# Value products of eight heads in one step, and the opening of the second attention inside the rounds of the logits

## The chip, the cores and the metric
The kernel runs on one core of one Trainium2 chip. The metric is the device time of one execution in microseconds (us), and of several executions the median. The engines are TensorE (PE), VectorE (DVE), ScalarE (ACT), GpSimd (POOL), and SyncE (SP), whose queue issues most transfers.

## The reference
Two transformer layers on 32 batches of 256 tokens of width 128. The change lies in the second layer and in the routing ahead of it:

```python
xn = layernorm(x)
# attention, 16 heads of 8
q, k, v = split(xn @ Wqkv_w.T + Wqkv_b)
scores = (q @ k.T / sqrt(8)) * exp(-|distance_decay| * |i - j|)
attn = softmax(scores) @ v @ out_w.T + out_b
# experts: 8, of which each token takes the two with the largest logits
logits = xn @ wg.T + bg
out = sum over the two: (silu(g) * u) @ Wdown[e].T * weight      # hidden size 512
x = x + attn + out
```

The first layer is an additive attention and a feed-forward part with blockwise FP4 rounding; the change does not touch its steps.

## The kernel before
The program is a row of blocks, each of which ends on all engines before the next begins: the first layer (to about 481 us in the profile), the routing block (481 to 565), and the main block (565 to the end).

**The routing block** has eight rounds of four batches. In a round DVE normalises the rows of four batches (`norms`), PE transposes them (L1032), ACT copies the transposed rows to `xnR` and the plain ones to `y` (L1015, L1016), PE multiplies `xnR` by the router's weights, 8 columns each (L1039), and DVE adds the bias (`logits`, L1068). The rounds are a loop. After them DVE alone works out the slot of each token among its experts' rows and a table of 144 expert tiles.

**The main block** starts with the opening: DVE, ACT zero the stacks `qst`, `kst` and the columns beside the values `va`; PE transposes the first batch (`nT`), makes its queries and keys (`qk`, L1438) and values (`v`, L1442); ACT and DVE split `qk` into three bf16 parts (`split_a`, `rest_a`, `split_b`, `rest_b`); SP sends the parts to DRAM (`parts_home`, L1337) and loads them back stacked (`stack`, twelve transfers, L1345). Meanwhile POOL scatters the rows of all tokens to the experts' places in DRAM (`moe_x_rows`, L1833 and L1852): 64 scatters for each token's first expert, then 72 more. SP waits for all of them (`scattered`) before it loads the first expert rows `xr` and weights `wst` (`first_loads`), and PE waits for those before the first batch with experts (`first_tiles`).

Then come 32 batches of 16 slots each, one slot per head. In a slot PE makes the scores of that head (L1519), transposes those of the head two slots back (`turn`, L1481), does the attention steps that `SLOT_OPS` puts there, and the expert steps of `TILE_OPS`. DVE multiplies the scores by the decay and takes the row maximum (L1757), ACT or POOL subtracts from it (L1589, L1814), ACT takes the exponential after the transpose into a buffer `pt` (L1583). The batches are of three kinds: 7 without experts (`FIRST`, 0 to 6), 23 with six expert tiles each (`MOE`, 7 to 29), and 2 last ones (`LAST_ONES`), in which DVE also adds the experts' rows back (`add_slot_rows`). Batches 1 to 6 and 8 to 29 are loops of two batches a pass; the jump back at the end of a pass is the loop's back edge.

The attention steps share one PSUM bank, `misc`, and hand it on in a fixed order by the counts `misc_full` and `misc_free`:
- `pv`: the value products of four heads (L1489), each head in 32 columns of the array; ACT copies the result to `ot` (L1563).
- `oT`: two transposes of `ot` (L1504); DVE divides by the sum (`normalise`, L1695 reciprocal and L1697 product) into `at`.
- `aT`: transposes of `at` (L1506), copied by ACT; `pr`: the output projection (L1508), added to `x` by DVE (L1704).
- `nT`, `qk`, `v`: the same as in the opening, for the batches to come. `BEFORE` names the steps that belong to the batch before.

The expert steps are `gu`, the gate and up products of a tile (L1459), in slots 0, 3, 5, 8, 10, 12, and `yx`, its down product and the transpose of a later tile's rows (L1466, L1472), in slots 4, 6, 9, 11, 13, 15. After a `yx` DVE copies both results (`yx_copy`, L1713 and L1714). The `gu` of slots 5, 10 and 12 wait for the copies of the slot just before. In DVE's program of a slot `normalise` stands ahead of `yx_copy`, and both ahead of L1757; the two products `hidden` (L1677, L1679) follow it.

## Time and profile before

| | us |
|---|---|
| median of 3 runs | 1724.79 (1723.2 to 1730.83) |
| the profiled execution | 1722.21 |
| its span, first to last instruction | 1720.4 |
| PE busy | 1402.4 (82%) |
| DVE busy | 1258.9 (73%) |
| POOL busy | 879.5 (51%) |
| ACT busy | 730.4 (42%) |

A busy share is a mean over stages with different limits. The mean granted clock of TensorE is 0.9 of full speed; it is low (0.5) from the end of the first layer until the main block is under way.

### The profile page before, as it was taken

To read this page: it belongs to the slowest core of one execution; us is meant where nothing else is said; L and a number is where in the kernel's file an instruction comes from. 1 tells how busy PE (TensorE), PEld (TensorE's weight loads), DVE (VectorE), ACT (ScalarE), POOL (GpSimd) and SP (SyncE) were. 2 spreads that over 40 slices of the span, in tenths; PEclk is the share of its full clock that TensorE was granted. 3 is DMA by queue.
4 is the path that set the end of the run, shared out by engine and by line. 5 is a ranking of instruction groups with operands and counts; after the bars stand their busy time and mean duration, and the time that the engine had idled before them with its cause. 6 is when DMAs were issued, how large, how long until landed. Compare 5 with 4: busy or idle time off the path is not lost.

```text
span 1720.4 us, 41466 instructions
## 1 busy us (share of the span) xinstructions
PE 1402.4 (82%) x10969; PEld 1129.6 (66%) x10970; DVE 1258.9 (73%) x4102; ACT 730.4 (42%) x1472; POOL 879.5 (51%) x1235
## 2 busy tenths in 40 slices
PE   8882666665664388889999999999999999999976
PEld 5671444443463255568888888888888888888854
DVE  5747999999847477777667777776776677767757
ACT  2212333333232288884444444444444444444445
POOL 0002666666610677635555555555555555555545
PEclk9777788878755599999999999999999999999988
DMA  6000000000030355465566655556666555555666
GB/s 216 1 1 0 1 0 0 0 0 0 1 83 0 79 98 99 96 119 142 130 133 140 141 131 128 134 137 130 132 132 147 125 137 128 136 137 127 138 160 215
DMA packets 145909, 165.85 MB, mean 96 GB/s; under 512 B 16304, under 2 KB 95984, under 8 KB 145680
## 3 DMA queue, kind: packets, MB, share of 16 engines
q1 hardware_dynamic: 137040, 146.72, 37.5%
q0 software_dynamic: 8768, 18.11, 3.8%
q14 instruction: 78, 0.64, 0.2%
q8 instruction: 23, 0.38, 0.1%
HBM read 128.83 MB, written 35.94 MB: 96 GB/s over the span
## 4 chain that ended last, share of the span: by engine, by line
PE 45%; DVE 9%; issue 6%; ACT 3%; DMA 2%; DVEq 1%; SPq 1%; POOL 0%; ACTq 0%; POOLq 0%
PE bank L1459 15%; PE bank L1481 8%; PE bank L1489 6%; PE bank L1466 5%; PE bank L1519 5%; DVE sc L1757 3%; PE bank L1438 2%; DVE hh L1677 2%; ACT sc L1589 1%; ACT pt L1583 1%; PE bank L1504 1%; PE bank L1442 1%; PE bank L1508 1%; DMA wdm<-moe_slot_rows 1%; DMA kst<-qk_parts 1%
## 5 line engine op out<-in xcount | busy, mean ns | idle before, releaser
L1814 POOL TENSOR_SCALAR sc<-sc,rmx 128x256 f32<-128x256 f32 x768 | 384.9, 512 | 409.3 <-DVE rmx L1757 407.0
L1757 DVE CUSTOM_DVE_ANT_0 sc<-bank,decay 128x256 f32<-128x256 f32 x1024 | 386.5, 419 | 263.5 <-PE bank L1519 261.2
L1583 ACT ACTIVATE pt<-bank 128x512 f32<-128x512 f32 x512 | 305.0, 596 | 251.0 <-PE bank L1481 240.7
L1481 PE MATMUL bank<-ident,sc 128*128 128x128 f32 x2048 | 317.0, 276 | 7.3 <-POOL sc L1814 5.2
L1459 PE MATMUL bank<-yx,wst 128*128 128x128 f32 x2208 | 276.1, 278 | 5.6 <-DVE yx L1714 5.6
L1459 PEld LDWEIGHTS bank<-yx,wst 128*128 128x128 f32 x2208 | 258.9, 192 | 24.0 <-DVE yx L1713 10.2
L1481 PEld LDWEIGHTS bank<-ident,sc 128*128 128x128 f32 x2048 | 242.7, 142 | 25.7 <-ACT pt L1583 7.6
L1519 PE MATMUL bank<-kst,qst 96*128 96x256 bf16 x1024 | 200.7, 278 | 26.4 <-DMA kst<-qk_parts 15.7
L867 PE MATMUL bank<-wgu,f_xqT 128*128 128x352 f32 x256 | 114.8, 607 | 85.9 <-DVE f_hq L686 84.9
L1578 ACT ACTIVATE hh<-bank 128x512 f32<-128x512 f32 x138 | 82.5, 598 | 235.3 <-PE bank L1459 235.3
L1466 PE MATMUL bank<-wdm,hh 128*128 x1104 | 150.5, 279 | 9.0 <-issue 9.0
L1829 POOL DMA_INDIRECT moe_slot_rows<-yx,xr x138 | 140.0, 1015 | 29.0 <-issue 25.8
L1466 PEld LDWEIGHTS bank<-wdm,hh 128*128 128x128 f32 x1104 | 133.9, 191 | 24.1 <-issue 24.1
L1489 PE MATMUL bank<-pt,va 128*32 128x256 f32 x2048 | 139.1, 389 | 9.0 <-ACT nT L1563 3.8
L1833 POOL DMA_INDIRECT moe_x_rows<-y,slot x128 | 124.4, 972 | 42.4 <-issue 42.1
L867 PEld LDWEIGHTS bank<-wgu,f_xqT 128*128 128x128 f32 x256 | 61.4, 252 | 123.0 <-issue 109.7
L1519 PEld LDWEIGHTS bank<-kst,qst 96*128 96x128 bf16 x1024 | 93.4, 100 | 72.7 <-DVE rmx L1757 25.2
L1589 ACT ACTIVATE sc<-sc,rmx 128x256 f32<-128x256 f32 x200 | 94.9, 503 | 43.7 <-DVE rmx L1757 43.1
L814 ACT ACTIVATE f_sg<-bank 128x704 f32<-128x704 f32 x32 | 24.3, 758 | 192.9 <-PE bank L867 192.9
L1679 DVE SCALAR_TENSOR_TENSOR hh<-hh,bank 128x512 f32<-128x512 f32 x138 | 94.8, 687 | 4.8
L639 POOL TENSOR_TENSOR f_x<-f_x 128x512 f32<-128x512 f32 x16 | 27.2, 1702 | 132.6 <-DVE f_x L634 132.6
L1677 DVE SCALAR_TENSOR_TENSOR hh<-hh,bank 128x512 f32<-128x512 f32 x138 | 94.2, 683 | 0.0
(272 smaller groups left out, 2185.8 us busy)
## 6 DMA issues: line engine op xcount, KB each, us to landing
wst<-in_w_gate_t_dram SPq DMA_DIRECT2D x141, 256.0 KB, 2.9
wst<-in_w_up_t_dram SPq DMA_DIRECT2D x141, 256.0 KB, 3.6
qk_parts<-qkp SPq DMA_DIRECT2D x32, 384.0 KB
qst<-qk_parts SPq DMA_DIRECT2D x192, 64.0 KB
kst<-qk_parts SPq DMA_DIRECT2D x192, 64.0 KB
xr<-moe_x_rows SPq DMA_DIRECT2D x144, 65.0 KB, 3.2
xT<-in_h_t_dram SPq DMA_DIRECT2D x8, 512.0 KB, 8.7
y<-moe_slot_rows SPq DMA_DIRECT2D x8, 512.0 KB, 16.9
```

What stands on the lines that cost most here:

```text
L867: mm = pe.matmul(bank[2 * g + k][:, 0:FI], xqT[j][:, k * P:(k + 1) * P], wgu[:, g * FI:(g + 1) * FI], start=True, stop=True)
L1459: mm = pe.matmul(b[:, c * P:(c + 1) * P], wst[i % NW][:, o:o + P], yx[(i - 2) % NY][:, D:2 * D], start=True, stop=True)
L1466: mm = pe.matmul(G_BANK[:, 0:D], hh[i % 2][:, c * P:(c + 1) * P], wdm[:, bass.ds(col + c * D, D)], start=(c == 0), stop=(c == HC - 1))
L1481: mm = pe.transpose(T_BANK[u % 2][:, c * S + i * P:c * S + (i + 1) * P], sc[u % 4][:, i * S + c * P:i * S + (c + 1) * P], ident[:, :])
L1489: mm = pe.matmul(misc[i * VW:(i + 1) * VW, 0:S], va[j][:, (c * H1 + g * HG + i) * VW:(c * H1 + g * HG + i + 1) * VW], pt[(g % 2) * HG + i] ...
L1519: mm = pe.matmul(S_BANK[s % 2][:, i * S:(i + 1) * S], qst[j][:, s * S + i * P:s * S + (i + 1) * P], kst[j][:, s * S:(s + 1) * S], start=Tr ...
L1583: act.activation(pt[u % (2 * HG)][:, :], T_BANK[u % 2][:, :], ACT.Exp, scale=-1.0).then_inc(exped, 1)
L1677: dve.scalar_tensor_tensor(hh[i % 2][:, :], hh[i % 2][:, :], 1.0, g_bank(i, j)[:, :], ALU.add, ALU.mult).then_inc(h_half, 1)
L1757: ins = dve.tensor_tensor_reduce(sc[s % 4][:, i * S:(i + 1) * S], S_BANK[s % 2][:, i * S:(i + 1) * S], decay[:, i * S:(i + 1) * S], 1.0, - ...
L1814: pool.tensor_scalar(sc[s % 4][:, i * S:(i + 1) * S], sc[s % 4][:, i * S:(i + 1) * S], -1.0, rmx[:, q:q + 1], ALU.mult, ALU.add).then_inc( ...
L1829: pool.indirect_dma_start(slot_rows[:, :], bass.IndirectOffsetOnAxis(ap=xr[j][i][:, D:D + 1].bitcast(U32), axis=0), yx[i % NY][:, 0:D], No ...
L1833: pool.indirect_dma_start(x_rows[:, :], bass.IndirectOffsetOnAxis(ap=slot[:, t:t + 1], axis=0), y[:, t * RW:(t + 1) * RW], None).then_inc( ...
```

## The change
Two things change, and what makes room for them.

1. The value products take eight heads a step instead of four: `pv0` and `pv1` instead of `pv0` to `pv3`, at slots 10 and 2; the output is 512 columns of `misc`, ACT copies 512, `oT` does four transposes (slots 14 and 4), and `normalise` does one reciprocal of 16 columns and two products. `pr` moves to slot 8 and `aT` to slot 6. The buffers `pt` grow from 8 to 10.
2. The opening goes into the rounds of the logits. The rounds are written out instead of looped; in round 0 PE makes the queries and keys of batches 0 and 1 and the values of both from `xnR`; the splits and sums stand in rounds 0 to 5; POOL zeroes the stacks; SP sends and loads the first stack in the routing block. The logits of a round go to one bank, and DVE adds the bias once per round.

For room, `qst`, `kst` and `va` take the memory of `xT` and `lk` of the first layer, and three of the eight chunks `rows1` of the end take that of the expert weights `wst`; SP then waits for the last loads of `wst` before it loads them.

```diff
+        HALF = H1 * S // 2
+        qst = [wide[0:KZ, j * HALF:(j + 1) * HALF].bitcast(BF16) for j in range(2)]
+        kst = [wide[0:KZ, (2 + j) * HALF:(3 + j) * HALF].bitcast(BF16) for j in range(2)]
+        va = spans
...
+                sp.wait_ge(stack_zeroed, 4)
+                send_parts(sp, 0, 0)
+                load_stack(sp, 0, 0)
...
+                for st in (*qst, *kst):
+                    pool.memset(st.bitcast(F32), 0.0).then_inc(stack_zeroed, 1)
...
+                for r in range(RDS):
...
+                            mm = pe.matmul(bank[4][:, o:o + NE], xnR[j][:, k * P:(k + 1) * P], wgt[:, :],
                                            start=True, stop=True)
-                        mm.then_inc(lg_ready, 1)
+                    mm.then_inc(lg_ready, 1)
+                    if r == 0:
+                        for j, b in ((0, 7), (1, 5)):
+                            for k in range(2):
+                                mm = pe.matmul(bank[b][:, k * S:(k + 1) * S], wqkv[:, k * D:(k + 1) * D], xnR[j][:, :],
+                                               start=True, stop=True)
+                            mm.then_inc(misc_full, 1)
+                        for k in range(4):
+                            mm = pe.matmul(bank[6][:, k * D:(k + 1) * D], xnR[k // 2][:, k % 2 * P:(k % 2 + 1) * P],
+                                           wqkv[:, 2 * D:3 * D], start=True, stop=True)
+                        mm.then_inc(misc_full, 1)
...
+                for r in range(RDS):
+                    if r < RDS - 1:
+                        norms(r + 1)
+                    logits(r)
+                    if r == 0:
+                        qk_out(0)
+                    if r == 1:
+                        rest_a(0)
+                    if r == 2:
+                        rest_b(0)
+                        qk_out(1)
+                        v_out()
+                    if r == 5:
+                        rest_a(1)
...
-        SLOT_OPS = {2: ["pv3"], 3: ["v"], 4: ["oT3"], 5: ["aT"], 6: ["pv0"], 7: ["pr"], 8: ["oT0"], 9: ["nT"],
-                    10: ["pv1"], 11: ["oT1"], 12: ["qk"], 14: ["pv2"], 15: ["oT2"]}
-        OPENING = ("nT", "qk", "v", "nT", "qk")
-        BEFORE = ("pv3", "oT3", "aT", "pr")
+        SLOT_OPS = {2: ["pv1"], 3: ["v"], 4: ["oT1"], 6: ["aT"], 8: ["pr"], 9: ["nT"], 10: ["pv0"], 12: ["qk"], 14: ["oT0"]}
+        OPENING = ("qk", "qk", "v")
+        BEFORE = ("pv1", "oT1", "aT", "pr")
...
+                    pe.wait_ge(exped, m * UNITS + (g + 1) * HP + EARLY)
+                    for a in range(2):
+                        for c in range(2):
+                            for i in range(HG):
+                                u = g * HP + a * HG + i
+                                mm = pe.matmul(misc[i * VW:(i + 1) * VW, a * S:(a + 1) * S],
+                                               va[j][:, (c * H1 + u) * VW:(c * H1 + u + 1) * VW],
+                                               pt[PT[u]][:, c * S:(c + 1) * S], start=(c == 0), stop=(c == 1))
...
-                    act.activation(dst[:, :], misc[:, 0:S], ACT.Copy).then_inc(misc_free, 1)
+                    act.activation(dst[:, :], misc[:, 0:2 * S if op[:2] == "pv" else S], ACT.Copy).then_inc(misc_free, 1)
...
+                    dve.reciprocal(rz[:, :], misc[:, :].rearrange("p (x w) -> p x w", w=VW)[:, :, HD1]).then_inc(rz_done, 1)
+                    dve.wait_ge(rz_done, m * 2 + i + 1)
+                    for k in range(QT):
...
+                        ins = dve.tensor_tensor(v, o[:, :, k, :, 0:HD1], z[:, :, k, :].unsqueeze(3).broadcast_to((P, 2, HG, HD1)),
+                                                ALU.mult)
```

The order of the instructions shows the moves at three places. The line numbers of the changed kernel are its own: L1608 there is L1519 before, L1566 is L1481, L1576 is L1489, L1544 is L1459, L1590 is L1504 and L1595 is L1506.

PE in round 0 of the changed kernel; before, the rounds are a loop of the first two rows alone:

```order
L1094 MATMUL bank<-ident,xnR_in 128x128 x8
L1103 MATMUL bank<-wgt,xnR 128x8 x8
L1109 MATMUL bank<-xnR,wqkv 128x256 x4
L1113 MATMUL bank<-wqkv,xnR 128x128 x4
L1094 MATMUL bank<-ident,xnR_in 128x128 x8
```

Eight projections (matmuls in the program's count) now stand between the thin products of round 0 and the transposes of round 1.

PE in slots 5 and 6 of a batch with experts, before (slot 5 from its turn on: `aT`, `gu`; slot 6: scores, turn, `pv0`):

```order
L1481 MATMUL bank<-ident,sc 128x128 x4
L1497 REGISTER_ALU
L1506 MATMUL bank<-ident,at 128x128 x2
L1450 REGISTER_ALU
L1459 MATMUL bank<-yx,wst 128x128 x8
L1517 REGISTER_ALU
L1519 MATMUL bank<-kst,qst 128x256 x2
L1481 MATMUL bank<-ident,sc 128x128 x2
L1479 REGISTER_ALU
L1481 MATMUL bank<-ident,sc 128x128 x2
L1497 REGISTER_ALU
L1489 MATMUL bank<-pt,va 32x256 x8
```

And of the change, the same two slots:

```order
L1608 MATMUL bank<-wide 128x256 x2
L1566 MATMUL bank<-ident,sc 128x128 x4
L1535 REGISTER_ALU
L1544 MATMUL bank<-yx,wst 128x128 x8
L1606 REGISTER_ALU
L1608 MATMUL bank<-wide 128x256 x2
L1566 MATMUL bank<-ident,sc 128x128 x2
L1564 REGISTER_ALU
L1566 MATMUL bank<-ident,sc 128x128 x2
L1583 REGISTER_ALU
L1595 MATMUL bank<-ident,at 128x128 x2
```

`aT` stands one slot later, behind the `gu` of slot 5 instead of ahead of it, and `pv0` is no longer in slot 6.

DVE between the two batches of a loop pass, before (end of slot 15 and start of the next slot 0; L1757 is the decay and maximum, L1684 `rest_a`, L1713 the copy of `yx`, L1695 and L1697 the division). At the end of a pass the same rows follow, with the jump behind L1684:

```order
L1757 ISA rmx 128x1
L1683 REGISTER_ALU
L1684 TENSOR_TENSOR qk<-qk,qkp 128x512
L1694 REGISTER_ALU
L1695 RECIPROCAL rz<-bank 128x8
L1696 REGISTER_ALU
L1697 TENSOR_TENSOR at<-bank,rz 128x2x32
L1709 REGISTER_ALU
L1713 COPY yx<-bank 128x128
L1714 TENSOR_SCALAR yx<-bank,xr_5 128x128
L1752 ISA
L1753 REGISTER_ALU
```

Of the change (L1834 is the decay and maximum, L1770 and L1774 the division, L1759 `rest_a`, L1790 the copy of `yx`):

```order
L1770 RECIPROCAL rz<-bank 128x16
L1771 ISA
L1774 TENSOR_TENSOR at<-bank,rz 128x64 x2
L1829 REGISTER_ALU
L1834 ISA sc,rmx<-bank,decay 128x256
L1834 ISA rmx 128x1
L1834 ISA sc,rmx<-bank,decay 128x256
L1834 ISA rmx 128x1
L1758 REGISTER_ALU
L1759 TENSOR_TENSOR qk<-qk,qkp 128x512
L1786 REGISTER_ALU
L1790 COPY yx<-bank 128x128
```

The division of slot 15's transposes stood behind the end of the batch, in slot 0; that of slot 14's now stands ahead of slot 15's multiply, and slot 0 begins with the copy of `yx`.

## Rows read from the trace of the kernel before

**Rows 1.** Stretches: length, busy us (instructions) of PE, PEld, DVE, ACT, POOL, PE clock, DMA share, GB/s

```profile
590.00:765.00 175.00, 143.08 (x1251) 101.76 (x1252) 132.75 (x602) 145.23 (x326) 116.34 (x129) 0.96 0.54 99
765.00:1645.00 880.00, 838.68 (x7671) 723.58 (x7673) 619.81 (x2393) 375.75 (x693) 488.79 (x868) 1.00 0.59 135
```

**Rows 2.** Waits of PE, 800 to 1640: total us, times, longest us

```profile
PE bank L1506 <- DVE at L1697: 13.3, 21, 0.6
PE bank L1438 <- DVE at L1697: 9.6, 22, 0.4
PE bank L1466 <- issue: 8.6, 23, 0.5
```

**Rows 3.** Timeline of PE, batches with experts: start, us, engine, line, operation

```profile
990.69 0.38 PE L1519 MATMUL bank<-kst,qst 96*128 96x256 bf16 x2
...
1000.62 1.07 PE L1489 MATMUL bank<-pt,va 128*32 128x256 f32 x16
1001.62 0.39 PE L1519 MATMUL bank<-kst,qst 96*128 96x256 bf16 x2
...
1007.86 0.44 PE L1506 MATMUL bank<-ident,at 128*128 128x128 f32 x2 [0.63 <-DVE at L1697]
1008.55 2.02 PE L1459 MATMUL bank<-yx,wst 128*128 128x128 f32 x16 [0.26 <-DVE yx L1714]
...
1010.64 0.60 PE L1481 MATMUL bank<-ident,sc 128*128 128x128 f32 x4
1011.17 1.07 PE L1489 MATMUL bank<-pt,va 128*32 128x256 f32 x16
...
1024.89 0.60 PE L1481 MATMUL bank<-ident,sc 128*128 128x128 f32 x4
1025.92 1.13 PE L1438 MATMUL bank<-nT,wqkv 128*128 128x256 f32 x4 [0.43 <-DVE at L1697]
...
1028.68 0.38 PE L1519 MATMUL bank<-kst,qst 96*128 96x256 bf16 x2
...
1039.20 1.07 PE L1489 MATMUL bank<-pt,va 128*32 128x256 f32 x16
```

**Rows 4.** Timeline of DVE, slot 5 and behind a back edge

```profile
1007.58 0.22 DVE L1697 TENSOR_TENSOR at<-bank,rz 128x64 f32<-128x64 f32 x1
...
1036.30 0.21 DVE L1695 RECIPROCAL rz<-bank 128x8 f32<-128x8 f32 x1 [2.09 <-issue]
```

**Rows 5.** Timeline of POOL: first scatter, the break between the halves, last scatter

```profile
567.17 1.21 POOL L1833 DMA_INDIRECT moe_x_rows<-y,slot  x1 [0.18 <-issue]
...
650.74 0.78 POOL L1845 COPY xr<-pad_id 128x1 int32<-128x1 int32 x6 [1.93 <-DMA moe_x_rows<-y,slot]
...
746.75 0.96 POOL L1852 DMA_INDIRECT moe_x_rows<-hh,padrow_i  x1 [0.30 <-issue]
```

**Rows 6.** Timeline of SP's queue and PE at the first batch with experts

```profile
755.75 0.37 SPq L1324 DMA_DIRECT2D xr<-moe_x_rows  x1
...
758.49 0.33 SPq L1324 DMA_DIRECT2D xr<-moe_x_rows  x1
...
768.34 1.95 PE L1459 MATMUL bank<-yx,wst 128*128 128x128 f32 x16
```

**Rows 7.** The page's DMA issues: KB each, us to landing

```profile
xr<-moe_x_rows SPq DMA_DIRECT2D x144, 65.0 KB, 3.2
```

**Rows 8.** Timeline of PE at the start of the main block

```profile
569.57 2.07 PE L1438 MATMUL bank<-nT,wqkv 128*128 128x256 f32 x4 [0.91 <-ACT nT L1563]
...
593.88 1.03 PE L1519 MATMUL bank<-kst,qst 96*128 96x256 bf16 x4 [15.68 <-DMA kst<-qk_parts]
```

**Rows 9.** Timeline of PE in one round of the logits

```profile
504.93 1.95 PE L1032 MATMUL bank<-ident,xnR_in 128*128 128x128 f32 x8
506.67 3.42 PE L1039 MATMUL bank<-wgt,xnR 128*128 128x8 f32 x16
509.94 1.95 PE L1032 MATMUL bank<-ident,xnR_in 128*128 128x128 f32 x8
```

More of the change, by code:

```diff
@@ L99, in build @@
         padrow_i = sb("padrow_i", [P, NE], U32)
+        PAIRS = [(0, 0), (0, 1), (0, 2), (1, 0), (1, 1), (2, 0)]
+        KZ = 96
+        VW = 32
+        wide = sb("wide", [P, TOK])
+        spans = [sb(f"span{j}", [P, 2 * BANK]) for j in range(2)]
+        qk = sb("qk", [P, 2 * S])
+        qkp = sb("qkp", [P, 3 * 2 * S], BF16)
+        assert 4 * H1 * S // 2 == TOK and 2 * H1 * VW == 2 * BANK
         until_l1 = ExitStack()
@@ L184, in build @@
         mask = sba("mask", [P, H0])
-        lk = [sba(f"lk{j}", [P, 2 * BANK]) for j in range(2)]
+        lk = spans
         s_all = sba("s_all", [P, NT * 2 * H0])
@@ L1187, in build @@
         NM = len(MISC_OPS)
+        BEFORE_0 = (*BEFORE, "v")
         AHEAD = {"nT": 2, "qk": 2, "v": 1}
@@ L1198, in use @@
             if isinstance(n, int) and n == 0:
-                return len(OPENING) + [o for o in MISC_OPS if o not in BEFORE].index(op)
-            first = len(OPENING) - len(BEFORE) + n * NM
+                return len(OPENING) + [o for o in MISC_OPS if o not in BEFORE_0].index(op)
+            first = len(OPENING) - len(BEFORE_0) + n * NM
             if not isinstance(n, int) or n < NB - 2:
@@ L1389, in body @@
                                 sp.wait_ge(y_out[(FREE + k) % 2][i], (MB + 1 - k) // 2 * 16)
-                        sp.wait_ge(n_copied, NB)
+                        sp.wait_ge(n_copied, NB - 2)
+                        for i in range(NW):
+                            sp.wait_ge(w_in[i], (MB * TPB // NW + 1) * 32)
                         for k in range(2):
@@ L1524, in body @@
                         for op in SLOT_OPS.get(s, []):
-                            if unused(n, op):
+                            if unused(n, op) or first and op in BEFORE_0:
                                 continue
@@ L1626, in _ @@
                     exp(NB, s)
-                for op in ("pv3", "aT"):
+                for op in ("pv1", "aT"):
                     evacuate(op, use(NB, op))
@@ L1737, in body @@
                             m = n if s else n - 1
-                            if first and (s == 0 or op in BEFORE):
+                            if first and (s == 0 or op in BEFORE_0):
                                 continue
```

202 lines of the change are left out of this document (97 added, 105 removed).

## Prediction, made before the changed kernel ran

> **What bounds the kernel now.** I read the page first (span, slices of the clock), then the stretches, then who TensorE (PE) waits for, then the order of events around the steps that move. The stretch 765 to 1645 holds the 23 batches with experts, half of the time: PE is busy 838.7 of its 880 us at full clock (1.00), VectorE (DVE) 620, so PE sets the pace there [rows 1]. Its 41 us without work are mostly three waits: 13.3 for `at` ahead of the transposes `aT`, 9.6 for `at` ahead of `qk`, 8.6 of its own issue ahead of a down product [rows 2]. In 590 to 765 (seven batches without experts) no engine is full: PE 143, DVE 133, ScalarE (ACT) 145 of 175 [rows 1]. But another worker runs beside it: GpSimd (POOL) scatters rows from 567.17 to 747.7, one at a time, and after the last has landed the queue of SyncE (SP) loads the first expert rows at 755.75 [rows 5, 6]. The first expert product starts at 768.34 [rows 6]. Ahead of all this lie eight rounds of logits at 5.01 us each [rows 9] and the opening, at whose end PE has idled 15.68 us for `kst` [rows 8].
>
> **The change part by part.** The profiled execution took 1722.2 us (span 1720.4), against a median of 1724.8; sums are made against the profile.
>
> 1. *The rounds (before the main block).* They are PE's: 1.95 of transposes and 3.42 of 16 thin passes, the next transposes 3.27 after those began, no idle ahead of either [rows 9]. So what is added to PE in round 0 lengthens them. A pass of a 128-row weight load costs 3.42/16 = 0.21 there; the value projection is 8 such passes (1.7), the two query/key projections 8 passes of 256 columns, twice as long (3.4): +5.1. Upper end: 2.07 for each query/key projection by itself [rows 8] and half of that for each 128-column half of the value one, 6.2; lower end: the same columns at full clock, half, 2.6, if this dense work raises the clock. I take 5.1: the clock was low through all eight rounds. The splits, sums and bias adds put on DVE and ACT are hidden: DVE waits for PE in each round, and loses three of four logits adds. The zeroing that goes to POOL lies beside work that waits for PE's first load, and is wanted only by the stack loads.
>
> 2. *The opening and the seven batches.* What is removed is large: from the first scatter at 567.17 to the first score at 593.88 go 26.7 us, of which the new block needs about 1.5. In the seven batches, too, PE's waits for `ot` and `at` shrink. But this stretch ends when the *scatter* allows. POOL issues 136 scatters: from 567.17 to the end of the last at 746.75 + 0.96, and a scatter lands 1.93 after that (the wait that stands at 650.74): 182.5 us from first issue to last landing [rows 5]. The change touches none of them. Behind it SP needs 1.2 to the first row load and 2.74 to the second [rows 6], 3.2 for that to land [rows 7], and PE and DVE about 1 for transposes and copy: 182.5 + 8.2 = 190.7. Before, the first expert product came 768.34 - 567.17 = 201.2 after the first scatter. So the saving is 10.5, whatever the batches gain: even at their old length (768.34 - 593.88 = 174.5) they would end at 1.5 + 174.5 = 176 and PE would stand for 15 us. All that steps in these batches save goes into that wait. PE then resumes at the low clock. After the old wait four passes of scores took 1.03 where two take 0.38 at full clock [rows 8, 3]; the stretch 590 to 765 has a mean clock of 0.96, that is 7 us of full clock missing, 2 of them before PE resumed [rows 1, 8]. Ends 0 and +5; PE is full with experts, so I take +3. The Trainium skill ("TensorE: Matmul & The Clock Gate", HAM oscillation) says an idle gap sends the array back to half clock and each burst after it starts cold: by that rule a longer stand here is paid again in the experts' first products, and the trace agrees at 593.88. Part 1 and 2 together: +5.1 - 10.5 + 3 = **-2.4**.
>
> 3. *A batch with experts, from the value product of slot 2 to the scores of slot 13.* Now 28.06 (1000.62 to 1028.68) [rows 3]. A value step of four heads takes 1.00 to the next instruction (1000.62, 1001.62) [rows 3] and begins 0.53 after the transposes ahead of it (1010.64, 1011.17), where an ordinary step begins 0.44 after (four passes of 0.11; at 1024.89 they are busy 0.60). Its 16 passes are four deep in columns of 32, 256 columns each at 0.11 per 128: 0.85. So entering and leaving this form costs 0.09 + 0.15 = 0.24, and one of each two such costs goes. Terms: slot 6's step moves into slot 10, -0.24; slot 2 takes over the second half of slot 14's, +0.85; `qk` no longer waits for slot 11's division (it starts 1.03 after 1024.89, not 0.44), -0.59; output transposes leave slots 8 and 11, -0.55 with their stalls; `aT` leaves the shadow, +0.21. The wait of slot 5 does *not* go: the expert product at 1008.55 waits for DVE's copy of the rows, and DVE does the division first. With `aT` in slot 6 PE stands there for the same chain, and the division becomes one reciprocal (0.21) and two products (0.22 each, 0.18 apart) instead of one of each [rows 4]: +0.20. In slot 3 the value projection waits for ACT's copy of 512 columns (0.60 instead of 0.38): +0.12. Sum 0.0.
>
> 4. *From slot 13 to the next slot 2.* Now 9.93 when the program runs on (990.69 to 1000.62) [rows 3] and 10.52 at the loop's back edge (1028.68 to 1039.20) [rows 3], which is every second batch: DVE stands 2.09 there [rows 4]. PE's own work falls by 1.09 (slot 14's step) and 0.37 (issue), and grows 0.21. But the transposes of slots 0 and 2 need DVE's multiply and POOL's subtraction, and these do not get shorter by as much: I count stalls of 0.25 and 0.1. That gives -0.9 for the run-on batch. At the back edge DVE is the path: its division moves ahead of slot 15's multiply and is 0.2 longer, the 2.09 stays, and slot 2 comes no earlier: +0.1. Mean -0.4, with 3 and small stalls that go -0.5 per batch. Ends: -1.1 (the back edge hides too) and 0. Over 23 batches **-11.5**, from -25 to 0.
>
> 5. *The end.* Nothing lies beside the last value step: +0.85 for 16 more passes, +0.22 copy, +0.21 transposes, +0.2 division, +1.5; in the two last batches fewer steps and divisions, -1. **+0.5**, from -2 to +3.
>
> Sum: -2.4 - 11.5 + 0.5 = -13.4: 1708.8 for the profiled execution, 1711 beside the median; I say 1710.
>
> **The rivals.**
> *The whole gain of the loop.* If the DVE chain at the back edge has slack that I don't see, all batches save about 1.1: -25 in the loop, -27 in all, 1698. For it: the 2.09 begins at issue, not at a wait. Against: the slot after it was late already, 10.52 against 9.93 [rows 3].
> *The loop gains nothing.* DVE and POOL hold turns in every batch as at the back edge: 1722. For it: slots 13 to 15 lose an expert-free cover of 1.1 us. This would read as no change.
> *The scatter is no gate.* If scatters could go faster, the opening's 25 us and some 2 us in each of seven batches would count: near -50, 1675. Against: their spacing is 1.26 us whatever DVE does [rows 5]; (746.75 - 567.17)/135 is 1.33, a break between the two halves included. The Trainium skill ("SBUF — State Buffer", SBUF: two separate sides) says that VectorE's two-port operations keep GpSimd from writing descriptors, so less DVE work beside the scatter should quicken it; the spacing here is the same in every stretch that I read, so I give this 0.03.
> *Slower: the move of the division ahead of slot 15's multiply.* If the turns of slots 0 and 2 come 0.5 later in every batch than now (POOL's subtraction of slot 14 released a division later, then a row write of 1 us ahead of the next), the loop loses 11, with +2 before it: 1735. It decides from 0.45 per batch on. Against: the run-on batch has PE reach slot 0 only 4.4 after slot 13.
> *The change does nothing* is part of the second rival: the order of PE's instructions does change.
>
> **How the numbers follow.** The forecast, the loop at -0.2 to -0.8 per batch, has 0.50; the whole gain 0.18; nothing gained 0.20; no gate 0.03; slower 0.07; the remaining 0.02 a hidden cost in the rounds. The range from 1694 to 1721 leaves out the last three and part of the second rival. A measurement of this kernel tells 0.5% (8.6 us, below 1716 or above 1733.5) from no change. Faster: 0.46 of the forecast, both gains: 0.68. Same: 0.25. Slower: 0.07.
>
> **What would show it.** The rounds end 4 to 5 us later; first score 1 to 2 us after the block begins; no idle of PE before it. Seven batches without experts finish in under 170 us; then PE, ACT and DVE stand 15 to 30 us for `xr` or the scatter, the largest single wait of the profile, and the first expert product comes 190 to 192 us after the first scatter. In the loop the waits of `qk` for `at` and of issue are gone, that of `aT` too, but the expert product of slot 5 waits over 1 us for `yx`; batches alternate between about 37.0 and 38.6 us where it was 38.0 and 38.6. The prediction is wrong if the first expert product comes before 188 us, if both kinds of batch shorten alike, or if the rounds grow by over 7 us.

## The result and the profile after

The change made the kernel slower: 1744.72 us median against 1724.03 (four runs each), a ratio of 1.0113 (95% interval 1.0087 to 1.0139). The profiled execution took 1744.67, its span 1742.9, which is 22.5 more than the span of before.

In some executions everything ahead of the first scatter comes up to 14 us later (it stands between 567 and 581 in the profiles of all kernels here, at 576 in a variant of the kernel before, e2), so I read stretches from the first scatter on, not clock times across kernels.

The first fence has the stretches of [rows 1] after the change, with the same columns.

```profile
590.00:765.00 175.00, 129.70 (x1104) 87.35 (x1102) 111.59 (x517) 126.12 (x277) 117.61 (x130) 0.89 0.44 87
765.00:1645.00 880.00, 817.14 (x7452) 710.31 (x7453) 585.46 (x2270) 356.45 (x625) 481.68 (x844) 0.97 0.58 132
```

From 765 to 1645 PE is busy 21.5 us less, and its clock is no longer 1.00. Cut at the first scatter, at the first expert product and at the last group of gate and up products of the experts (1640.23 before, 1665.22 after), the 22.5 split so:

| part | before | after | difference |
|---|---|---|---|
| start to first scatter | 567.17 | 568.81 | +1.6 |
| to first expert product | 201.2 | 204.2 | +3.0 |
| to last group of expert products | 871.9 | 892.2 | +20.3 |
| to the end | 80.2 | 77.7 | -2.5 |

So the question is the stretch with experts, where I had forecast a gain. PE's waits there (800 to 1640; columns as in [rows 2]):

```profile
PE bank L1544 <- DVE yx L1791: 26.2, 21, 1.3
PE bank L1608 <- DVE rmx L1834: 24.3, 10, 2.6
PE bank L1566 <- POOL sc L1874: 3.1, 12, 0.3
PE bank L1544 <- issue: 0.4, 2, 0.2
```

All three waits of [rows 2] are gone, as meant. The first row here is the wait of slot 5 for `yx`, 1.25 each. The second is new: ten waits of 2.4 us, one for each jump back of the loop (eleven passes, ten jumps). Batches that run on take 37.5 us (38.0 before), those behind a jump 41.1 (38.65 before). "Run on" means that the batch before ended without a jump. The timeline of DVE at one jump, which lies behind `rest_a` (L1759):

```profile
1044.16 0.69 DVE L1759 TENSOR_TENSOR qk<-qk,qkp 128x512 f32<-128x512 f32 x1
1047.98 0.29 DVE L1790 COPY yx<-bank 128x128 f32<-128x128 f32 x1 [3.14 <-issue]
1048.19 0.34 DVE L1791 TENSOR_SCALAR yx<-bank,xr 128x128 f32<-128x128 f32 x1
1048.45 0.41 DVE L1834 CUSTOM_DVE_ANT_0 sc<-bank,decay 128x256 f32<-128x256 f32 x1
```

and of PE beside it:

```profile
1044.23 2.05 PE L1544 MATMUL bank<-yx,wst 128*128 128x128 f32 x16
1046.11 0.39 PE L1608 MATMUL bank<-wide 96*128 96x256 bf16 x2
1046.33 0.60 PE L1566 MATMUL bank<-ident,sc 128*128 128x128 f32 x4
1049.28 0.44 PE L1608 MATMUL bank<-wide 96*128 96x256 bf16 x2 [2.34 <-DVE rmx L1834]
1049.71 1.09 PE L1566 MATMUL bank<-ident,sc 128*128 128x128 f32 x4
1050.72 2.99 PE L1576 MATMUL bank<-pt,span 128*32 128x256 f32 x32
```

DVE stands 3.14 where it stood 2.09 [rows 4], for nothing the profile can name ("issue"); its decay and maximum of slot 0 is late; PE stands 2.34 for it; and the value step behind takes 2.99 instead of 1.93. The stretches there (columns as in [rows 1]) say why:

```profile
1046.00:1049.00 3.00, 0.94 (x9) 0.67 (x7) 1.02 (x5) 1.19 (x2) 0.74 (x1) 1.00 0.30 87
1049.00:1050.00 1.00, 0.72 (x4) 0.40 (x4) 1.00 (x7) 0.00 (x0) 0.91 (x2) 0.75 0.82 303
1050.00:1052.00 2.00, 2.00 (x16) 0.92 (x18) 1.97 (x4) 0.60 (x1) 1.83 (x4) 0.50 0.06 16
1052.00:1053.00 1.00, 1.00 (x16) 0.54 (x12) 0.52 (x4) 0.00 (x0) 0.72 (x3) 0.55 0.31 102
```

About when PE resumes, the granted clock falls to 0.50 (1.2 GHz of 2.4) and stays there until about 1053. Each jump of this kernel thus costs PE twice. By the Trainium skill ("TensorE: Matmul & The Clock Gate", HAM oscillation) the work behind a gap that is long enough starts cold. The trace agrees at all ten jumps here; e7 and e9 below show that the length of PE's wait alone does not decide it.

The front, ahead of the first expert product, is the other loss. The timeline of POOL shows the wait between the halves of the scatter ([rows 5] had 1.93 there) and a second stop:

```profile
649.26 0.96 POOL L1893 DMA_INDIRECT moe_x_rows<-y,slot  x1 [0.30 <-issue]
660.32 0.78 POOL L1905 COPY xr<-pad_id 128x1 int32<-128x1 int32 x6 [10.10 <-DMA moe_x_rows<-y,slot]
...
723.61 0.96 POOL L1893 DMA_INDIRECT moe_x_rows<-y,slot  x1 [0.30 <-issue]
734.62 1.06 POOL L1893 DMA_INDIRECT moe_x_rows<-y,slot  x1 [10.05 <-issue]
```

The second stop comes after the 113th of 136 scatters. In the kernel before there is one behind the 113th too, of 3.81 us. PE meanwhile is done with its seven batches at about 738 and stands:

```profile
768.02 0.47 PE L1629 MATMUL bank<-ident,xr 128*128 128x128 f32 x1 [29.71 <-DMA xr<-moe_x_rows]
```

### The profile page after: what moved, and what is told of

It reads as the page before. It is cut to its first block, busy times and chain, and to the rows that moved or that the text cites. A ratio compares the mean times of both kernels' runs of the same rounds, so it can differ in the third digit from the quotient of the medians.

```text
span 1742.9 us, 40522 instructions
## 1 busy us (share of the span) xinstructions
PE 1404.2 (81%) x10965; PEld 1133.5 (65%) x10966; DVE 1229.7 (71%) x4006; ACT 715.5 (41%) x1404; POOL 893.3 (51%) x1243
## 4 chain that ended last, share of the span: by engine, by line
PE 38%; issue 9%; DVE 9%; POOL 8%; DMA 2%; DVEq 1%; SPq 0%; ACT 0%; POOLq 0%
PE bank L1544 13%; PE bank L1566 7%; POOL moe_x_rows L1893 7%; PE bank L1576 6%; PE bank L1551 5%; PE bank L1608 4%; DVE sc L1834 3%; PE bank L1523 1%; DVE yx L1791 1%; PE bank L1527 1%; DVE hh L1752 1%; DVE at L1774 1%; PE bank L1597 1%; DMA moe_x_rows<-y,slot 1%; PE bank L1557 1%
## 5 line engine op out<-in xcount | busy, mean ns | idle before, releaser
L1834 DVE CUSTOM_DVE_ANT_0 sc<-bank,decay 128x256 f32<-128x256 f32 x1024 | 387.8, 420 | 298.5 <-PE bank L1608 296.9
L1566 PE MATMUL bank<-ident,sc 128*128 128x128 f32 x2048 | 332.1, 283 | 18.2 <-POOL sc L1874 14.3
L1544 PE MATMUL bank<-yx,wst 128*128 128x128 f32 x2208 | 278.6, 280 | 30.5 <-DVE yx L1791 28.7
L1544 PEld LDWEIGHTS bank<-yx,wst 128*128 128x128 f32 x2208 | 258.8, 193 | 57.4 <-DVE yx L1790 43.8
L1566 PEld LDWEIGHTS bank<-ident,sc 128*128 128x128 f32 x2048 | 240.4, 144 | 59.1 <-issue 18.7
L1608 PE MATMUL bank<-wide 96*128 96x256 bf16 x1024 | 202.7, 280 | 60.5 <-DVE rmx L1834 37.2
L1889 POOL DMA_INDIRECT moe_slot_rows<-yx,xr x138 | 145.3, 1053 | 28.3 <-issue 26.4
L1608 PEld LDWEIGHTS bank<-wide 96*128 96x128 bf16 x1024 | 94.4, 100 | 98.8 <-DVE rmx L1834 51.9
L1576 PE MATMUL bank<-pt,span 128*32 128x256 f32 x2048 | 141.4, 423 | 8.1 <-ACT nT L1646 5.0
L1551 PE MATMUL bank<-wdm,hh 128*128 x1104 | 145.9, 275 | 0.0
L1576 PEld LDWEIGHTS bank<-pt,span 128*32 128x32 f32 x2048 | 65.8, 121 | 65.4 <-issue 28.5
L1754 DVE SCALAR_TENSOR_TENSOR hh<-hh,bank 128x512 f32<-128x512 f32 x138 | 94.8, 687 | 4.8
```

Source lines behind the costliest of these rows:

```text
L1544: mm = pe.matmul(b[:, c * P:(c + 1) * P], wst[i % NW][:, o:o + P], yx[(i - 2) % NY][:, D:2 * D], start=True, stop=True)
L1551: mm = pe.matmul(G_BANK[:, 0:D], hh[i % 2][:, c * P:(c + 1) * P], wdm[:, bass.ds(col + c * D, D)], start=(c == 0), stop=(c == HC - 1))
L1566: mm = pe.transpose(T_BANK[u % 2][:, c * S + i * P:c * S + (i + 1) * P], sc[u % 4][:, i * S + c * P:i * S + (c + 1) * P], ident[:, :])
L1576: mm = pe.matmul(misc[i * VW:(i + 1) * VW, a * S:(a + 1) * S], va[j][:, (c * H1 + u) * VW:(c * H1 + u + 1) * VW], pt[PT[u]][:, c * S:(c + ...
L1608: mm = pe.matmul(S_BANK[s % 2][:, i * S:(i + 1) * S], qst[j][:, s * S + i * P:s * S + (i + 1) * P], kst[j][:, s * S:(s + 1) * S], start=Tr ...
L1834: ins = dve.tensor_tensor_reduce(sc[s % 4][:, i * S:(i + 1) * S], S_BANK[s % 2][:, i * S:(i + 1) * S], decay[:, i * S:(i + 1) * S], 1.0, - ...
```

## The experiments

### First round: the jump, the opening, the scatter

**e1** writes out DVE's loop over the batches with experts, **e2** does so in the kernel before:

```diff
+            if eng in (nc.vector,):
+                for n in range(FREE + 1, NB - LAST):
+                    body(n, n % 2, MOE)
+            else:
+                with eng.Fori(0, (MB - 1) // 2) as it:
...
```

> The changed kernel with VectorE's loop over the batches with experts written out (22 batches in a row, no jump on that engine); the other engines keep their loops. Theory (jump): behind each jump DVE stands 3.2 us before its next instruction, PE then stands 2.3 us and runs 3 us at half clock; without the jump every batch is like a run-on one, 37.5 instead of 41.1 us in 11 of them: 1744.7 - 39 = 1706, and the clock of the experts' stretch back at 1.00. Rival (order): the division ahead of slot 15's multiply makes every second batch long, whatever the jump: no change, 1744. Rival (fetch): straight code stands as long somewhere else: 1735 to 1745.

> The kernel before with the same edit. Theory (jump): the difference between its two kinds of batch, 38.65 and 38.05, goes in 10 or 11 of them: 1724 - 6.5 = 1717.5. With e1 it gives what the eight-head steps are worth where no jump stands in the way: the pairs 37.5 against 38.05. Rival (fetch): no change or slower, above 1723.

e1: 1712.39 (ratio to before 0.9938, 0.9912 to 0.9964). Most batches take 37.4; PE's waits for `rmx` are gone and the clock from 800 to 1600 is 1.00. e2: 1717.86 (0.9973, 0.9952 to 0.9994), nearly all batches 37.9 to 38.1. Both are near what the theory of the jump had (1706 and 1717.5): without jumps on DVE the change gains in the loop, 855.0 us against 866.1 from first to last group of expert products.

**e3** keeps the opening and takes the value steps of four heads back (`SLOT_OPS`, `values`, `normalise`, `ot`, `rz`, `pt` as before).

> The changed kernel with the value steps of four heads as before (slots, division, buffers); the opening inside the rounds stays. Theory: the first expert product comes about 4.7 us later than before as in the changed kernel (scatter's two stands of 10 us), the batches with experts take 38.05 and 38.65 again: about 1728 (1722 to 1732, since where the stack loads fall against the scatter can shift). Rival (the opening makes the loop slow too, by memory or banks): 1740 or more.

1725.85 (1.0026, 1.0002 to 1.0049), the experts' stretch 872.0 as before (871.9): the opening has no part in the 20 us. It gains nothing either, though the first score comes 26 us earlier with it (567.65 in the changed kernel, 593.88 before).

**e4** holds one stack load back:

```diff
+                    if isinstance(n, int) and n == 3:
+                        sp.wait_ge(scattered, NT * 16)
                     stack(n + 1, 1 - j)
```

(SP's loop over the batches without experts is written out for it.)

> The changed kernel; SyncE loads the stack of batch 4 only when the 64 scatters of the first half have landed. Theory (drain): GpSimd drains its scatters at two places, ahead of the second half and after the 113th of 136, and each drain is as long as the stack load that it meets, 10.1 and 10.05 us. The first then takes 2 us, so the 113th comes 8 us earlier, before the next stack load but one, and its drain is 2 to 4 us too: first expert product at 757 instead of 773.0, 1744.7 - 16 = 1729. Rival (scatter's own limit): the two stands stay 10 us, 1745 or more.

1731.75 (1.0061, 1.0036 to 1.0086), 13 less than the changed kernel. POOL in the same two places:

```profile
650.79 0.78 POOL L1911 COPY xr<-pad_id 128x1 int32<-128x1 int32 x6 [1.37 <-DMA moe_x_rows<-y,slot]
...
717.76 0.97 POOL L1899 DMA_INDIRECT moe_x_rows<-y,slot  x1 [3.33 <-issue]
```

10.10 and 10.05 became 1.37 and 3.33, and the first expert product came at 756.84. The timeline of SP's queue shows the stack loads beside them, first in the changed kernel, then in e4:

```profile
645.35 5.59 SPq L957 DMA_DIRECT2D wide<-qk_parts  x12
...
721.95 6.07 SPq L957 DMA_DIRECT2D wide<-qk_parts  x12
```

```profile
650.75 5.33 SPq L957 DMA_DIRECT2D wide<-qk_parts  x12
...
722.35 5.61 SPq L957 DMA_DIRECT2D wide<-qk_parts  x12
```

In the changed kernel both begin just ahead of a stop. In e4 the first begins behind the first stop, and the second behind the second stop, which now comes earlier. So POOL stops at two fixed places, and a stop that meets a stack load takes about 10 us, instead of 1.4 to 3.8 (e4 and the kernel before). The first is the program's own wait for its landed scatters. That POOL waits for landed scatters at the second too is inferred: the profile names nothing ("issue"). The Trainium skill ("DMA: Bandwidth & Descriptors", Queues, rings and completion order) says that each DMA engine takes turns between the queues at packet granularity; the trace agrees in so far as the scatters land late beside SP's loads.

### Second round: whose stand is it, and what depends on it

**e5** writes out TensorE's loop instead of DVE's (`eng in (nc.tensor,)`).

> The changed kernel with TensorE's loop over the batches with experts written out, VectorE's kept. TensorE's jump now lies about 1 us ahead of VectorE's, before it lay behind it. Theory A (own fetch): DVE's stand belongs to its own jump and stays at 3.2 us: 1744, same. Theory B (shared fetch): the stand grew from 2.09 to 3.2 because both engines jump together; without PE's jump it is 2.1 again, the loop loses 10 times 1.1 and part of the time at half clock: 1725 to 1733.

1746.82 (1.0143, 1.0110 to 1.0176). DVE's ten stands are 32.1 us in sum, as in the changed kernel (32.4): theory A holds, the stand belongs to DVE's own jump, and theory B fell.

**e6** moves one item of the table by one slot, so that the division stands behind the end of the batch again (the last batch's division then follows the batches):

```diff
-        SLOT_OPS = {..., 12: ["qk"], 14: ["oT0"]}
+        SLOT_OPS = {..., 12: ["qk"], 15: ["oT0"]}
```

> The changed kernel with the output transposes of the first half of the heads in slot 15 instead of 14, so that their division stands behind the batch's end again and slot 15's multiply and the jump come 0.6 us earlier. Theory (jump): the stand stays over 3 us and decides; slot 0's multiply comes no earlier than now, since the division now stands ahead of it: 1740 to 1746. Rival (my slower case, the division ahead of slot 15's multiply): the long batches go from 41.1 to 40.5 or less: 1738 or less.

1702.68 (0.9860, 0.9825 to 0.9896): 42 us less than the changed kernel, far from both expectations. Every batch behind the first takes 37.0, and the stand at the jump is not shorter but gone. DVE at the same place, where the jump lies behind L1759:

```profile
1037.27 0.73 DVE L1759 TENSOR_TENSOR qk<-qk,qkp 128x512 f32<-128x512 f32 x1
1037.93 0.24 DVE L1770 RECIPROCAL rz<-bank 128x16 f32<-128x16 f32 x1
```

A later division alone was not expected to do that. But moving it also takes three instructions out of DVE's program ahead of the loop, which begins at instruction 1151 instead of 1154.

**e7** leaves the loops and changes DVE's order in slot 5: the copies of `yx` ahead of the division, and the copy of `nin` two slots later.

```diff
-                        if s == 4 and not unused(n, "nT"):
+                        if s == 6 and not unused(n, "nT"):
...
+                        for f in (yx_ops, slot_ops) if s == 5 else (slot_ops, yx_ops):
+                            f()
```

> The changed kernel, loops kept; on VectorE the copies of the expert rows in slot 5 stand ahead of the division, and the copy of the next rows for nT goes from slot 4 to slot 6. PE waits 1.25 us there in every batch for these copies (26.2 us in 21 waits). Theory: that wait goes to 0.3 or less and nothing is late for it, since PE reads the division's result only 2.5 us later: 1744.7 - 23 = 1722 (1715 to 1728). Rival (the time comes back at slot 6's transposes or in slot 8's expert product): 1738 or more.

1729.00 (1.0033, 1.0012 to 1.0055), 15.7 less. The wait for `yx` fell from 26.2 to 10.8 us, not to nothing: 0.5 is left of each 1.25, and run-on batches take 36.7 instead of 37.5. PE's ten waits at the jump are as long as in the changed kernel (2.36 to 2.59), yet the clock fell to 0.50 behind five of them only: those batches take 40.6 to 41.7, the other five 39.1.

**e8** joins e1, e4 and e7 (DVE's loop over the batches without experts is written out as well).

> The changed kernel with VectorE's loops written out, the stack load of batch 4 behind the first half of the scatter, and VectorE's order of e7. Theory, if the parts add up: 1744.7 - 32 - 13 - 23 = 1677 (1670 to 1690). Rival (they share a cause): over 1695.

1679.91 (0.9755, 0.9721 to 0.9790), 64.8 less than the changed kernel. The three parts alone gave 32.3, 13.0 and 15.7, 61.0 in sum: they add up.

### Third round: the place of the loop in the program

Increments of a semaphore that nobody waits for are put ahead of DVE's loop. They run once. Behind them they change where the loop lies, and they take time themselves: about 0.1 us each, which in the changed kernel falls into the 27 us that DVE waits there anyway.

```diff
                 def first_tiles():
+                    for _ in range(3):
+                        dve.sem_inc(dve_passed, 1)
```

**e9** does this to e6 with 3, **e10** and **e11** to the changed kernel with 7 and 29.

> The kernel of the division behind the jump (37.0 us in every batch, no stand of DVE at the jump, 1702.7) with three increments of a semaphore that nobody waits for ahead of DVE's loop over the batches with experts, so that the loop begins at the same instruction number as in the changed kernel (1154 of DVE's program instead of 1151). Theory (place): where the loop lies in DVE's program decides whether the jump stands; the stand of 3.2 us is back, in 10 or 11 of the jumps, with long batches of about 40: 1730 to 1745. Rival (content: what stands behind the jump, or when DVE reaches it): no stand, 37.0 everywhere, 1703.

> The changed kernel with seven such increments ahead of DVE's loop: it begins at instruction 1161, as in the kernel before, where the stand was 2.09 us. Theory (place): the stand is 1.9 to 2.3 instead of 3.2, the wait of PE behind it under 1.5 us and its drop to half clock mostly gone: 1720 to 1733. Rival (content): 3.2 us, 41 us batches, 1745.

> The changed kernel with 29 such increments: the loop begins at instruction 1183, 32 behind that of the kernel without a stand (1151). Theory (place, repeating every 32 instructions): no stand, batches of 37.5 us, 1705 to 1712. Rival (place, but with another period): a stand of 2 to 3 us, 1725 to 1745. Rival (content): 3.2 us, 1745.

e9: 1734.37 (1.0066, 1.0037 to 1.0095), and the stand is back:

```profile
1040.56 0.73 DVE L1759 TENSOR_TENSOR qk<-qk,qkp 128x512 f32<-128x512 f32 x1
1043.75 0.26 DVE L1770 RECIPROCAL rz<-bank 128x16 f32<-128x16 f32 x1 [2.45 <-issue]
```

In e9 PE's waits at the jump are 1.38 to 1.92, and the clock fell behind five of them.

e10: 1747.76 (1.0129, 1.0085 to 1.0173), slower than expected although its stand is only 2.42 us: PE still waits 2.0 and loses its clock behind all ten, so its long batches stay at 41.0. e11: 1728.16 (1.0019, 0.9994 to 1.0043); its stand of 2.15 leaves PE waits of 1.35, the clock stays at 1.00 behind nine of ten, and those long batches are 38.7 to 39.0 (behind the longest wait, 1.65, it fell, and that batch took 40.7). A period of 32 instructions is refuted.

**e13** makes the opposite move: the changed kernel with all its work in place, but three starting increments of semaphores issued by SP instead of DVE, so that the loop begins at 1151. **e14** moves it by 61.

```diff
-                dve.sem_inc(scored_max, EARLY)
-                for v in subbed_high:
-                    dve.sem_inc(v, EARLY // 2)
...
+                sp.sem_inc(scored_max, EARLY)
+                for v in subbed_high:
+                    sp.sem_inc(v, EARLY // 2)
```

> The changed kernel with the same work in the same order on VectorE, but its three starting increments of semaphores issued by SyncE instead, so that DVE's loop over the batches with experts lies three instructions earlier, where the kernel without a stand has it (1151, jump at 1478). Theory (place alone): no stand at the jump, PE has no 2.3 us wait, batches of 37.5 us throughout: 1705 to 1715, faster than before. Rival (it takes both the place and the division behind the jump): a stand of 2 to 3 us, long batches of 39 to 41: 1725 to 1745.

> The changed kernel with 61 idle increments ahead of DVE's loop: it begins at instruction 1215, 64 behind the place without a stand. Theory (place, repeating every 64 instructions): no stand, 1705 to 1715. Rival (no such period, or not the place): 2 to 3.3 us, 1725 to 1747.

e13: 1712.35 (0.9950, 0.9926 to 0.9974). Three instructions, no work moved, and the change is 0.5% faster than before instead of 1.1% slower. DVE at the jump and PE's waits from 800 to 1640:

```profile
1036.18 0.69 DVE L1762 TENSOR_TENSOR qk<-qk,qkp 128x512 f32<-128x512 f32 x1
1036.78 0.28 DVE L1793 COPY yx<-bank 128x128 f32<-128x128 f32 x1
```

```profile
PE bank L1547 <- DVE yx L1794: 27.5, 22, 1.3
PE bank L1569 <- POOL sc L1874: 5.8, 23, 0.6
```

e14: 1751.93 (1.0163, 1.0132 to 1.0194), with two stands at each jump, 2.0 and 1.4. A period of 64 is refuted.

Then a rule that all of this fits, with two numbers of the Trainium skill (named below): DVE holds two blocks of 256 instructions. The loop that ends at 1478 has no stand and those that end at 1481 have one, so a block begins at 1479 to 1481, and the one ahead of it near 1224. **e15** moves the changed kernel by 75, behind that, **e18** by 66, just ahead of it, **e16** the kernel before by 70.

> The changed kernel with 75 idle increments ahead of DVE's loop over the batches with experts, which then lies at instructions 1229 to 1556. Theory (blocks of 256): DVE holds two blocks of 256 instructions; the loop of 328 needs two where no block begins but one, and three otherwise, and one boundary lies at 1479 to 1481 (the loop ending at 1478 had no stand, those at 1481 did), so others at about 1224 and 1736. From 1229 to 1556 it needs two: no stand at the jump, 37.5 us in every batch, the wait of PE behind the jump gone: 1705 to 1716. The Trainium skill, Advanced Engine Details and Errata, ISA Cache, gives 256 instructions to a line and two lines; that is where the period comes from. Rival (only the exact place 1151 is free, or another period): a stand of 2 to 3.4 us, 1725 to 1752, as with 61 increments.

> The changed kernel with 66 increments, nine fewer than e15: the loop begins at 1220, just ahead of the boundary that theory puts at about 1224, and so needs three blocks again. Theory: a stand of 2 to 3.4 us at 10 jumps, 1725 to 1752. Rival (a slow drift with the distance moved): no stand, like e15.

> The kernel before with 70 idle increments ahead of DVE's loop (1231 to 1570 instead of 1161 to 1500). Theory (blocks): the 2.09 us stand is gone as well, all batches take 38.0 us, as with DVE's loop written out (1717.9): 1716 to 1719. Rival: stand stays, 1723.

e15: 1714.24 (0.9930, 0.9902 to 0.9958), no stand, 37.4 to 37.6 in nearly all batches. e18, nine instructions fewer: 1762.80 (1.0220, 1.0181 to 1.0259), with two stands at each jump:

```profile
889.52 0.29 DVE L1790 COPY yx<-bank 128x128 f32<-128x128 f32 x1 [2.32 <-issue]
889.73 0.34 DVE L1791 TENSOR_SCALAR yx<-bank,xr 128x128 f32<-128x128 f32 x1
892.06 0.42 DVE L1836 CUSTOM_DVE_ANT_0 sc<-bank,decay 128x256 f32<-128x256 f32 x1 [1.98 <-issue]
```

The second stand shows the boundary itself. In e18 the loop begins at 1220, DVE runs four instructions (the last is L1791) and stands ahead of the fifth; in e14 it begins at 1215, and DVE stands ahead of the tenth. Both are instruction 1224.

e16 lost its stand as expected (batches 38.0 and 38.1), but not its time: 1725.88 (1.0017, 0.9998 to 1.0037). Its experts' stretch is 869.8 against 871.9, yet ahead of the first expert row DVE now stands once for 6.37 us:

```profile
773.64 0.49 DVE L1722 COPY yx<-bank 128x128 f32<-128x128 f32 x2 [6.37 <-issue]
```

The view by source line says what fills them, the 70 increments themselves, one after the other (21 ns each, 0.1 us apart):

```profile
L1719 DVEq EVENT_SEMAPHORE  x70: 21/21/21, 766.7 to 773.5; - x70
```

Here DVE has no 27 us to hide them in. The first expert product comes 207.4 us after the first scatter instead of 201.2, and the first batch takes 40.1 instead of 37.8. Without these 6.4 us e16 would take about 1719.5, an estimate from the two figures, near the 1717.9 of e2.

The instruction numbers of DVE's loop (counted in the built program) against its stands per jump:

| kernel | loop | crosses 1224 and 1480 | stand, us |
|---|---|---|---|
| before | 1161 to 1500 | both | 2.1 |
| changed, e4, e5, e7 | 1154 to 1481 | both | 3.2 to 3.3 |
| e3 | 1169 to 1508 | both | 1.9 |
| e9 | 1154 to 1481 | both | 2.4 + 0.4 |
| e10 | 1161 to 1488 | both | 2.4 |
| e11 | 1183 to 1510 | both | 2.2 |
| e14 | 1215 to 1542 | both | 2.0 + 1.4 |
| e18 | 1220 to 1547 | both | 2.1 + 2.1 |
| e6, e13, e17 | 1151 to 1478 | one | none |
| e15 | 1229 to 1556 | one | none |
| e16 | 1231 to 1570 | one | none |

The Trainium skill ("Advanced Engine Details and Errata", ISA Cache) states lines of 256 instructions and two lines. The runs agree with both numbers: one boundary lies at 1224 and the next at 1479 to 1481, and a loop that lies in two of these blocks has no stand, one that lies in three has. A loop of 328 instructions needs two or three by its place alone.

The DMA queues on the profile's page show the loads themselves: packets, MB, share of 16 engines, first the changed kernel, then e13, in which DVE does the same work.

```profile
q14 instruction: 78, 0.64, 0.2%
```

```profile
q14 instruction: 28, 0.23, 0.0%
```

The row stands at 78 or 79 in every kernel of the table with a stand (but e4, see below), at 28 to 30 in e6, e13, e15 and e16. The difference is five packets of 8 KB for each of the ten jumps; between 890 and 1600 the changed kernel has them in every pass, e13, e6 and e16 have none. Two of the five are moved at the stand that is shown above, between 1044 and 1048. So a loop in three blocks loads instructions again in every pass, more than one block's worth if a block is 16 KB, as the same section of the Trainium skill has it. The rows do not name the engine: e4, e8, e12 and e17, in which SP's loop over the batches without experts is written out, have about 50 packets more than kernels with the same loop on DVE, in e17 without a stand of DVE. Why the stand is 1.9 in one place and 4.2 in another was not tested. In the table the first stand is longest where the loop ends just behind 1480 (1481: 2.4 to 3.3; 1488: 2.4; from 1500 on: 1.9 to 2.2), and a second one comes where the loop begins just ahead of 1224 (1215: 1.4; 1220: 2.1).

### The best version

**e12** joins e1, e4, e6 and e7; **e17** is the same with DVE's loop kept, at 1151.

> The changed kernel with the output transposes of the first half in slot 15, VectorE's loop written out, the stack load of batch 4 behind the first half of the scatter, and VectorE's copies of slot 5 ahead of the division. If the parts add up: the batches take 37.0 - 0.7 = 36.3 us, the first expert product comes at 757 to 760: 1679.9 - 23 x 0.4 = 1671 (1663 to 1680).

> All of the best kernel but with VectorE's loop kept, at instructions 1151 to 1478 where the theory of blocks has no stand: as fast as with the loop written out, 36.3 us in every batch, 1672 to 1684. Rival (place is not all): stands come back, over 1695.

e12: 1679.13 (0.9744, 0.9712 to 0.9777). e17: 1667.21 (0.9667, 0.9637 to 0.9696), 36.3 us in nearly all batches: 3.3% faster than before and the fastest that I ran, faster also than the 1672 that I had as the lower end. Its experts' stretch is 829.7 us against 834.0 of e12, whose straight code had a few batches of 37 to 38.

## Why the prediction was wrong

I forecast 1710, faster, with a range of 1694 to 1721; it was 1744.7, slower.

*Step 4 failed, and with it the sign.* I read the 2.09 us at the jump [rows 4] as a constant of the loop ("the 2.09 stays") and asked only how much slack stood behind it. It is no constant: whether it is there depends on the loop's place in DVE's program, and its size changes too. Both kernels have their loop in three blocks; the change moved its ends from 1161 and 1500 to 1154 and 1481, and the stand became 3.2. The start alone does not set the size: the changed kernel moved back to 1161 stands 2.4 and is as slow (e10). I gave the long batch +0.1; from slot 13 to the next slot 2 it was +1.4 (11.92 from 1038.80 to 1050.72, against 10.52), and another +1.07 from there to slot 13, where the value step runs at half clock (29.17 from 1050.72 to 1079.89, against 28.10 without a jump). Where the changed kernel has a stand of the old size, 2.15 in e11, the long batches are 38.8 against 38.65 before, which is my +0.1: the failed term is the stand. The run-on batch I had at -0.9; it was -0.6 (9.34, from 1079.89 to 1089.23, against 9.93):

```profile
1038.80 0.38 PE L1608 MATMUL bank<-wide 96*128 96x256 bf16 x2
...
1050.72 2.99 PE L1576 MATMUL bank<-pt,span 128*32 128x256 f32 x32
...
1079.89 0.38 PE L1608 MATMUL bank<-wide 96*128 96x256 bf16 x2
...
1089.23 1.93 PE L1576 MATMUL bank<-pt,span 128*32 128x256 f32 x32
```

Ten long batches at +2.5 and twelve others at -0.4 or so, with what lies behind the last whole one, make the +20.3, where I had -11.5. With the stand gone (e13) the experts' stretch was 854.4, that is -17.5. My *slower* rival named the place and a wrong cause. Its mechanism does exist: with the division behind the batch's end (e6) the stretch is 845.7 against 854.4 of e13, both without a stand, so the early division costs 0.4 per batch, under the 0.45 from which I had it decide. It wasn't what made the change slower. With both gone (e6) the stretch gains 26.2, what my rival of the whole gain had, -25.

*Step 2 failed as well.* That the scatter is the gate was right: the first score came at once, at 567.65, the seven batches took 170.7 us (I had under 170), and PE then waited 29.7, in the 15 to 30 that I gave. But of the "182.5 us from first issue to last landing" I wrote "The change touches none of them", and that was wrong. The change moved the stack loads in time, and one fell on each of POOL's two stops. From first scatter to first expert product I had 190.7, and +3 for the clock; it was 204.2. e4, with 189.2, shows that my sum held for a scatter that no stack load meets. I had not asked what the 3.81 us stop in the trace was. What the low clock behind the wait costs (my +3) was not measured by itself.

The spacing of the scatters, by contrast, stayed at 1.26 us, even where DVE was all but idle (columns as in [rows 1]):

```profile
740.00:765.00 25.00, 0.00 (x0) 0.00 (x0) 1.27 (x4) 0.84 (x2) 18.21 (x19) 0.55 0.16 53
```

So this case shows nothing of the gain by the rule that I had weighed from the Trainium skill ("SBUF — State Buffer", SBUF: two separate sides).

*Step 1 was mis-sized.* I forecast +5.1, with 2.6 as the lower end. The first scatter moved by 1.6, of which 0.8 lay ahead of the first thin products already; from the first to the last thin products the eight rounds grew by 0.8 (35.09 to 35.88). The eight projections took 4.8 (495.68 to 500.47), near the 5.1 that I had counted. But the clock rose behind them, and rounds 1 and 2 took 3.06 and 3.09 instead of 5.01 [rows 9]:

```profile
495.68 3.76 PE L1109 MATMUL bank<-xnR,wqkv 128*128 128x256 f32 x8
499.23 1.41 PE L1113 MATMUL bank<-wqkv,xnR 128*128 128x128 f32 x8
500.47 1.04 PE L1094 MATMUL bank<-ident,xnR_in 128*128 128x128 f32 x8
501.42 2.25 PE L1103 MATMUL bank<-wgt,xnR 128*128 128x8 f32 x16
503.53 1.07 PE L1094 MATMUL bank<-ident,xnR_in 128*128 128x128 f32 x8
```

The granted clock from 500.5 to 506.6 is 1.00, where it was 0.50. I had counted a rise of the clock for the added work alone, not for what follows it.

*Step 3 held.* From the value product of slot 2 to the scores of slot 13 it was 28.10 (1010.70 to 1038.80) against 28.06; I had +0.0. The wait for `yx` in slot 5 came as said, 1.25 us in every batch, and e7 shows that 0.75 of it goes with another order of two steps.

*Step 5* was +0.5 forecast and -2.5 measured. I did not follow it up.

Without the stand, and with the long stops of POOL, the kernel takes 1712 (e13). Without these stops too it would take about 1699 by the medians of e13 and e4, or 1692 by their profiles, both estimates. That is the lower end of my range, and it comes from other terms than mine (-17.5 in the loop for -11.5, -2.5 at the end for +0.5, +0.8 in the rounds for +5.1).

## What to carry to other kernels

When an engine stands on "issue" behind a loop's jump, count the instructions of the loop and where it begins: a stand there is not a constant, any edit ahead of the loop on that engine can switch it on or off, and a few idle instructions tell which. Measure a change to a loop with the jump's stand out of the way (loop written out, or moved), or the place is measured instead of the change. The count of instruction packets in the DMA queues of two profiles shows the loads at once. Idle instructions take time themselves (0.1 us each here), so put them where the engine waits anyway. And where a queue drains at a fixed place, ask what other transfer will be in flight there once the work around it gets faster.

## What I had not expected of the hardware

- Three instructions of no work, ahead of a loop of 328, are worth 32 us in 10 jumps (1744.7 against 1712.4).
- A PE wait at the jump was followed by half clock, and cost another 1 to 2.5 us, behind all ten waits of 2.4 (changed kernel) and of 2.0 (e10), but behind five of the ten of 2.4 in e7, five of the ten of 1.4 to 1.9 in e9, and one of the ten of 1.35 in e11. The length of the wait alone does not tell.
- Dense work of 4.8 us raised the clock for 6 us of thin work behind it, which became 4.0 us shorter: it paid for four fifths of itself.
- One POOL scatter is 1.26 us apart from the next, but the 113th is followed by a stop in every kernel, of 3.1 to 12.7 us.
- The place of the boundary between two blocks of instructions can be read from a second stand, to the instruction (e14, e18: 1224).
